# Layer 0 of a graph network: the distances' square root moved from GpSimd to ScalarE

### What does this kernel compute?

```python
q_dst = Q[dst] + rel_q[edge_type].reshape(-1, H, DH)
k_src = K[src] + rel_k[edge_type].reshape(-1, H, DH) + (time_emb @ Wt + bt).reshape(-1, H, DH)
euclid = jnp.sum(q_dst * k_src, axis=-1) / np.float32(np.sqrt(DH))
decay = jnp.exp(decay_scale[None, :] * decay_raw)          # decay_raw is a tanh
...
man_dist = jnp.linalg.norm(m[src] - m[dst], axis=-1)[:, None]
hyp = -hyp_beta[None, :] * man_dist * decay
logits = alpha * euclid * decay + (1.0 - alpha) * hyp
...                                                         # softmax over the edges of one dst, weighted sum of v_src
```

### Which lines change?

GpSimd's root and its constant row of halves are gone. ScalarE takes the square root of the same eight sums in place, right after the second half of the squares, by its Sqrt function, and signals VectorE itself. Sqrt is in another function table than Tanh and Exp, which the same turn uses, so that the table is changed twice a turn. GpSimd's gathers wait for the squares of the block that last used the buffer, where they waited for its root.

```diff
@@ -562,7 +562,6 @@
                      + part_buffers("win_parts_last", base_c, rows4_at + TPB * P, 1, [P, 2, 2 * D]))
 
         minus_place = weights0[:, 8 * D:8 * D + 1]
-        half_row = weights0[:, 8 * D + NBLK:8 * D + NBLK + TPB]
 
 
         keys_i = arena_a[:, 0:5 * TC * P].bitcast(I32).rearrange("p (k c f) -> p k c f", k=5, c=TC)
@@ -1231,20 +1230,9 @@
                 if n < NBLK:
                     if n >= RING:
                         e.wait_ge(g.gs_used, n - RING + 1)
-                        e.wait_ge(g.dist_ready, n - RING + 1)
+                        e.wait_ge(g.squares, 2 * (n - RING + 1))
                     for t in range(TPB):
-                        if t == 3 * TPB // 4 and n >= 2:
-                            pool_w_distances(e, n - 2)
                         pool_gather(e, GS[n % RING][:, t, :], src0, src_tix[:, n * TPB + t:n * TPB + t + 1], g.d_gs[n % RING])
-                elif n - 2 < NBLK:
-                    pool_w_distances(e, n - 2)
-
-        def pool_w_distances(e, k):
-            d2 = small[k % 2][:, 1, 0:TPB]
-            if k == 0:
-                e.wait_ge(g.l0_prep, 2)
-            e.wait_ge(g.squares, 2 * k + 2)
-            e.tensor_tensor(d2, d2, half_row, ALU.pow).then_inc(g.dist_ready, 1)
 
         def pool_l0_any(e):
             e.wait_ge(g.d_dst, 32 * NB)
@@ -1402,6 +1390,11 @@
             for t in range(4 * hf, 4 * hf + 4):
                 sq = e.activation(GS[r][:, t, 2 * D:3 * D], GS[r][:, t, 2 * D:3 * D], ACT.Square, accum_out=d2[:, t:t + 1])
             sq.then_inc(g.squares, 1)
+
+        def act_w_distances(e, k):
+            d2 = small[k % 2][:, 1, 0:TPB]
+            e.wait_ge(g.squares, 2 * k + 2)
+            e.activation(d2, d2, ACT.Sqrt).then_inc(g.dist_ready, 1)
 
         def act_w_high(e, k):
 
@@ -1458,6 +1451,7 @@
                     act_sums(e, i3, D + H, 1, 0, y_stored(i3, 0), SUM_BANKS_W)
                 if b1:
                     act_w_squares(e, i1, 1)
+                    act_w_distances(e, i1)
                 if b2:
                     e.wait_ge(g.max_cols, i2 + 1)
                     if i2 >= 2:
@@ -1919,7 +1913,6 @@
                             bc(base_col[:, 0:split], 2, TPB), ALU.subtract)
             e.tensor_tensor(near_col[1].rearrange("p (k t) -> p k t", t=TPB), dst_col[:, NEAR_A:TT].rearrange("p (k t) -> p k t", t=TPB),
                             bc(base_col[:, split:NBLK], 2, TPB), ALU.subtract)
-            e.memset(half_row, 0.5)
             e.memset(wd2_wide, 0.0)
             e.memset(wd1_2, 0.0).then_inc(g.l0_prep, 1)
             positions = dve_positions(e, own, True)
```

### What does the profiler show before the change?

The page is one execution under the profiler, slowest core; times in us unless marked ns, Lnnn a source line. Parts: engine busy times, 40 slices in busy tenths (PEclk is TensorE's granted clock), DMA queues, the critical chain, the costliest instruction groups (busy, mean ns, idle before and its releaser), DMA issues.

```text
span 4381.8 us, 85915 instructions
## 1 busy us (share of the span) xinstructions
PE 3270.3 (75%) x31243; PEld 2720.3 (62%) x31243; DVE 3304.8 (75%) x6630; ACT 2085.4 (48%) x6042; POOL 1914.4 (44%) x2179
## 2 busy tenths in 40 slices
PE   1388878878888824366655788859699999869995
PEld 1155555545555513366654778746699999769995
DVE  5488877768888744799976878867766666779997
ACT  2365655556666503588863567650222222234443
POOL 0377788868888540000002200000355555448883
PEclk7699999989999957677777789979899999989998
DMA  4678887778888610100002210115344444313331
GB/s 95 214 224 233 232 225 222 222 198 251 251 251 251 193 43 8 36 12 11 11 12 60 90 52 39 47 47 174 89 126 126 123 125 127 93 66 126 127 127 67
DMA packets 397009, 550.61 MB, mean 126 GB/s; under 512 B 80169, under 2 KB 311275, under 8 KB 396443
## 3 DMA queue, kind: packets, MB, share of 16 engines
q1 hardware_dynamic: 342427, 380.67, 29.1%
q0 software_dynamic: 54144, 164.25, 13.0%
HBM read 433.68 MB, written 111.07 MB: 124 GB/s over the span
## 4 chain that ended last, share of the span: by engine, by line
PE 35%; DVE 24%; POOL 21%; ACT 8%; issue 7%; DMA 3%; SPq 2%; DVEq 0%; POOLq 0%; ACTq 0%
POOL arena_a L1209 17%; PE psum L3733 5%; POOL arena_c L1247 4%; PE psum L3749 4%; PE psum L3684 4%; PE psum L3682 4%; PE psum L3036 3%; ACT arena_c L2999 2%; PE psum L3649 2%; PE psum L3708 2%; DVE arena_a L3229 2%; PE psum L3321 2%; PE psum L3731 2%; PE psum L3680 2%; DVE arena_c L3222 1%
## 5 line engine op out<-in xcount | busy, mean ns | idle before, releaser
L1209 POOL DMA_INDIRECT arena_a<-src_table,src_tix x808 | 842.1, 1042 | 431.0 <-issue 385.7
L3453 POOL TENSOR_SCALAR node_hot<-arena_c 128x128 fp32r<-128x128 f32 x575 | 367.3, 650 | 902.5 <-DVE arena_c L3341 567.9
L3471 DVE SCALAR_TENSOR_TENSOR msg_parts<-psum,msg_parts 128x512 fp32r<-128x512 f32 (+2 forms) x644 | 425.3, 660 | 259.0 <-ACT msg_parts L3620 227.0
L1403 ACT ACTIVATE arena_a<-arena_a 128x128 f32<-128x128 f32 x808 | 239.7, 298 | 435.4 <-DVE arena_a L1893 431.1
L3171 POOL TENSOR_SCALAR node_hot_dst<-arena_c 128x128 fp32r<-128x128 f32 x587 | 383.4, 671 | 122.8 <-DVE arena_c L3575 67.9
L3620 ACT ACTIVATE msg_parts<-psum 128x512 fp32r<-128x512 f32 (+2 forms) x325 | 186.4, 574 | 520.4 <-PE psum L3684 520.4
L3036 PE MATMUL psum<-arena_a,arena_c 128*128 128x150 f32 x1800 | 289.4, 331 | 173.6 <-ACT arena_c L3002 173.6
L3684 PE MATMUL psum<-arena_c,arena_a 128*128 128x128 bf16 x3675 | 406.5, 220 | 0.0
L3682 PE MATMUL psum<-arena_c,arena_a 128*128 128x128 bf16 x3675 | 406.4, 220 | 0.0
L3036 PEld LDWEIGHTS psum<-arena_a,arena_c 128*128 128x128 f32 x1800 | 283.8, 225 | 176.7 <-ACT arena_c L3002 176.7
L3161 POOL TENSOR_SCALAR arena_a<-arena_a,arena_c 128x2500 bf16<-128x2500 bf16 x8 | 60.3, 7540 | 710.2 <-DMA arena_a<-bucket_lists 710.2
(11 more groups left out here) (595 smaller groups left out, 9802.1 us busy)
## 6 DMA issues: line engine op xcount, KB each, us to landing
y_rows<-arena_c SPq DMA_DIRECT2D x101, 576.0 KB, 4.7
arena_a<-bucket_rows SPq DMA_DIRECT2D x150, 384.0 KB
arena_c<-near_keys SPq DMA_DIRECT2D x101, 256.0 KB
arena_b<-near_keys SPq DMA_DIRECT2D x101, 252.0 KB
arena_a<-bucket_rows SPq DMA_DIRECT2D x50, 448.0 KB
arena_a<-bucket_lists SPq DMA_DIRECT2D x25, 896.0 KB
pair_counts<-arena_c SPq DMA_DIRECT2D x25, 800.0 KB
arena_a<-bucket_lists SPq DMA_DIRECT2D x25, 704.0 KB
```

The costliest lines, as they stand in the source:

```text
L1209: e.indirect_dma_start(out_, None, table, bass.IndirectOffsetOnAxis(ap=idx, axis=0)).then_inc(sem, 16)
L3453: return e.tensor_scalar(node_hot[at % RING_M][:, i, :], iota_row, src_lo[:, b, 2 * k + j:2 * k + j + 1], None, ALU.is_equal)
L3471: e.scalar_tensor_tensor(out=to[:, 1, 0:nt, :], in0=bank[at % 4][:, 0:nt * P].rearrange("p (t f) -> p t f", f=P), scalar=0.0, in1=to[:, 0, ...
```

### How fast was the old version?

| what | value |
|---|---|
| median of 3 runs | 4382.58 us (4376.24 to 4385.61) |
| profiled execution, its own time | 4383.58 us |
| span of the profile | 4381.8 us |
| layer 0's loop in the span | from about 200 to 1530 us |
| TensorE, VectorE, ScalarE, GpSimd busy in the span | 75%, 75%, 48%, 44% |
| window 300 to 500 us: the four engines' busy us | 164.10, 170.41, 120.68, 151.62 (GpSimd x137) |
| window 1300 to 1500 us: the same | 177.95, 160.81, 126.54, 159.40 (GpSimd x147) |
| window 400 to 1300 us: VectorE L1964 waiting for GpSimd L1247 | 167.6 us, 66 times |
| window 400 to 1300 us: ScalarE L1403 waiting for VectorE L1893 | 289.6 us, 125 times |

### What was predicted before the run?

GpSimd was taken to bound layer 0's plain turns at 12.18 us, afterwards the loop through TensorE and ScalarE at about 12.6. Gains of 33 and 12 us less 20 gave about 25 us less; trimmed a little: 4363 us, range 4330 to 4402.

### Did it help?

Slower: a run takes 1.8% more time than it did.

The kernel after takes 4460.13 us (median of 8 runs, 4452.34 to 4467.24), against 4383.7 us before (8 runs, 4376.24 to 4387.09) in the same sessions: ratio 1.0175, 95% interval 1.0163 to 1.0187, slower by some 77 us. The profiled execution's span is 4460.7 us. All of the difference lies in layer 0's loop: TensorE's idle-filling products, six instructions in each of the 101 turns, run from 209.2 to 1516.8 us in the trace before and from 209.3 to 1595.2 us after. Behind the loop nothing moved: TensorE is busy 2116.59 us from 1530 us to the end before, 2115.77 us from 1610 us to the end after.

A forecast was written before the change was run, and what follows sets the result against it.

The forecast's parts named there:

- GpSimd leaves the path: Layer 0's loop: 1.68 us of root and a hand-over leave GpSimd, whose turn falls to about 10.3 us.
- The closed loop: Layer 0's turn: products, VectorE's differences, squares, root, copy, last sums, products; 1.5 us enter, VectorE's 1.06 us lateness comes back.
- New turn about 12.6 us, everywhere: Layer 0's loop: 12.18 + 1.5 - 1.06 us in every turn, bound by the loop through TensorE and ScalarE.
- The rest of the sum: Layer 0's turns: 25 with position gathers gain 33 us, some 23 early gain 12, some 50 plain lose 20; about 25 less.
- ScalarE's busy time before: ScalarE in layer 0's loop: about 8.2 us a turn, rising to 11.0 with loads and root, below 12.
- The second load, before the tanh, hides behind the idle-filling products: ScalarE in layer 0's turn: the second 1.28 us table load should cost nothing, hidden behind TensorE's idle-filling products.
- The strongest way to slower: Layer 0's loop: VectorE regains only half its lateness, a turn takes 13.1 us, kernel near 4407 us; slower had chance 0.26.

### Why was the prediction wrong?

The forecast was 4363 us, faster; the kernel came out 1.75% slower, near 4460 us. **The main cause: the first table load and the root hold back ScalarE's copy that TensorE waits for before its last sums, this wait grows from 0.6 to 2.0 us a turn, and behind it TensorE's clock falls, in about every second turn, for some products to the lower of its two levels (1.2 of 2.4 GHz; granted 0.50 of full speed from 1169 to 1171 us).** Filling that wait with two products whose results nobody uses, with nothing else changed, brought the kernel from 1.0175 to 0.9979 of the time before (4381.78 us, where the kernel before, timed beside it, took 4390.61) and the granted clock of the window from 900 to 1300 us from 0.91 to 0.99.

- **GpSimd leaves the path: right.** Its gathers went from 431.0 to 737.3 us of idle time ahead of them, while the kernel slowed down. Nothing of the loss came from there: with the root left out on both engines the turn was 11.42 us, and the gathers kept pace.
- **The closed loop: right, and right in size.** The prediction put 1.28 us of table load and 0.2 us of root into the loop of products, differences, squares, root, copy, last sums and products, and took back the 1.06 us by which VectorE came late: a turn of 12.6 us. With the wait filled and the clock up, nearly all turns took 12.69 to 12.75 us, and in the kernel after the quick ones 12.73 us.
- **"New turn about 12.6 us, everywhere": this is the step that failed.** It took every TensorE duration from a trace with the clock near full (0.97 to 1.00 in the windows from 300 to 1500 us), and put what a slower clock would cost at nothing without giving a reason. After the change, turns of 12.73 and some 14.4 us alternate: the six products that only fill TensorE's idle time take 2.74 us in one and 4.43 us in the next, 1.69 of the 1.73 us by which the turns differ. They stand on the loop, between the last sums and the next turn's products, so what they lose the turn loses: 82.5 us over 101 turns against the kernel with the wait filled, whose loop is 82.1 us shorter. The total loss against the kernel before is some 77.
- **The rest of the sum was near.** With the wait filled and the clock near full the kernel was 0.21% quicker than before, about 9 us. The sum gave 25 us at a turn of 12.6 us; 0.14 us more in each of 101 turns takes 14 off, and leaves 11. One reading was off, and no term hung on it: ScalarE's busy time before was put at 8.2 us a turn, rising to 11.0; the windows from 300 and from 1300 us give 7.9 and 7.7, and some 10.6 with the wait filled.
- **The second load, before the tanh, hides behind the idle-filling products: right.** In one turn after, the tanh ends at 1210.71 us, and those products, which began at 1210.22, hold TensorE until the next turn's products start at 1213.94.
- **The strongest way to slower was the wrong one.** The forecast saw the danger, 4407 us, in VectorE regaining only half of its lateness. VectorE regained all: its second operation even waits 0.20 us for the products now. The longer wait could be had from the row that the forecast itself read, 0.61 us and 1.5 on top, where 2.0 were measured. That the clock would fall behind such a wait stood in no row that the forecast shows.

On TensorE's clock the Trainium skill, in "TensorE: Matmul & The Clock Gate", section "A second HAM failure mode: psum-queue depth-cycling", tells of a kernel whose TensorE idles briefly between groups of matmuls, so that its clock goes to and fro between half and full. The trace here agrees: six products at 2.74 us and at 4.43 us in turn, with a wait of 2.0 us ahead of each. On the load, the Trainium skill, in "ScalarE: Activation LUTs", section "What ACT_TABLE_LOAD costs", gives 1283 ns, as measured here, and a drain of about 1380 ns on top. This trace shows no such drain: the load starts 0.01 us behind the last read of the squares (1207.01 to 1207.02 us), and the root 0.02 us behind the load.

That the place and not the work cost the time was shown directly: the same root with both loads, placed three copies later, behind the one that TensorE waits for, made the kernel 3.0% faster than before (4261.01 against 4390.61 us, turn 11.25 us). What the runs do not tell is why the clock falls in about every second turn and not in each.

### What carries over to other kernels?

When a change lengthens a wait of TensorE's, price the work behind that wait at the low clock too, above all where products meant to fill idle time stand on the path: here a wait longer by 1.4 us a turn cost some 80 us in a loop of 101 turns by the clock alone. Before putting a table load on ScalarE, look at which of its next instructions another engine waits for; standing ahead of one such copy or behind it was the difference between 1.75% slower and 3.0% faster. And relieving the engine that bounds a loop gains only the distance to the next bound, so follow the loop that closes next, at the clock that it will get.

### What was not expected of the hardware?

- With one wait of 2.0 us a turn TensorE's clock fell in about every second turn: 0.88 granted over a slow turn, 1.00 over the quick one behind it. In the slow turn around 1168 us it fell not during the wait (1.00 granted from 1165.5 to 1167.5 us) but when the products ran again (0.50 from 1169 to 1171 us). With the wait at 0.4 to 0.8 us in nearly all turns, or filled, the idle-filling products stayed at 592 to 599 ns on average over the loop, against 741 ns with it.
- The pattern is a regular one over most of the loop: quick and slow turns alternate (12.73 and 14.46 us), and a mean of 13.6 us shows neither.
- A change of ScalarE's table cost its 1.28 us and next to nothing beside it, and copies ran right behind the root with no further load.
